# One-column sums of squared keys moved behind the first two groups of value tiles

**Profiler page.** How to read it: one execution, slowest core, us unless ns; L and a number is a source line. 1 busy time by engine, 2 the same in 40 slices (tenths; PEclk the granted TensorE clock), 3 DMA queues, 4 the chain that set the end, 5 groups by cost and what they waited for, 6 DMA issues and landing times.

```text
span 729.9 us, 10186 instructions
## 1 busy us (share of the span) xinstructions
PE 682.6 (94%) x3474; PEld 514.1 (70%) x3474; DVE 536.8 (74%) x827; ACT 296.9 (41%) x559; POOL 334.7 (46%) x211
## 2 busy tenths in 40 slices
PE   7979899999999999999999999899888988999997
PEld 4476765867667586675856578787744667999997
DVE  2898879798797978979699745456656736766764
ACT  1633333607245071542704122155123643555552
POOL 0482394866938579394872212053100302553540
PEclk8989999999999999999999999999999999999999
DMA  9500000000000000000233090510520011344400
GB/s 323 209 0 2 1 14 2 1 0 2 14 0 0 0 13 1 0 0 0 70 161 129 1 388 1 231 58 0 196 107 1 0 40 50 131 174 158 143 20 14
DMA packets 12078, 48.49 MB, mean 66 GB/s; under 512 B 1808, under 2 KB 2064, under 8 KB 10768
## 3 DMA queue, kind: packets, MB, share of 16 engines
q1 hardware_dynamic: 10896, 46.34, 17.0%
q10 hardware_dynamic: 1152, 1.77, 0.7%
HBM read 47.84 MB, written 0.26 MB: 66 GB/s over the span
## 4 chain that ended last, share of the span: by engine, by line
PE 76%; DVE 15%; issue 4%; ACT 2%; DMA 1%; POOL 1%; DVEq 0%; SPq 0%; ACTq 0%
PE ps L1298 13%; PE ps L1277 9%; PE ps L1259 6%; PE ps L1475 6%; PE ps L1477 5%; PE ps L1476 5%; PE ps L1413 4%; PE ps L1290 4%; PE ps L1291 4%; PE ps L1292 4%; PE ps L1244 2%; PE ps L1458 2%; PE ps L1379 2%; PE ps L1281 2%; DVE M L836 2%
## 5 line engine op out<-in xcount | busy, mean ns | idle before, releaser
L411 POOL TENSOR_TENSOR psums<-psums,S 128x512 f32<-128x512 f32 x104 | 148.9, 1432 | 9.1
L1298 PE MATMUL ps<-S,V 128*128 128x512 f32 x256 | 128.8, 594 | 1.4 <-ACT S L533 1.4
L846 DVE SCALAR_TENSOR_TENSOR S<-ps,krstd,maskT 128x512 f32<-128x512 f32 x128 | 93.4, 740 | 28.6 <-POOL krstd L390 24.1
L836 DVE TENSOR_TENSOR M<-M,S 128x512 f32<-128x512 f32 x112 | 104.5, 933 | 0.4
L1290 PE MATMUL ps<-QH,KH 128*128 (+1 forms) x128 | 97.0, 758 | 1.5 <-DVE S L846 1.5
L1277 PE MATMUL ps<-wkv,ctxT 128*128 128x128 f32 x512 | 86.6, 297 | 0.2 <-ACT K L515 0.2
L419 POOL TENSOR_TENSOR KL<-K,KH 128x512 fp32r<-128x512 f32 x32 | 49.0, 1536 | 80.7 <-ACT K L515 80.7
L872 DVE TENSOR_TENSOR S<-S,ps 128x512 f32<-128x512 f32 x128 | 77.2, 681 | 10.4 <-PE ps L1311 10.4
L470 POOL TENSOR_TENSOR guL<-gu,guH 128x1408 fp32r<-128x1408 f32 x16 | 51.5, 3217 | 64.4 <-ACT guH L655 64.4
L533 ACT ACTIVATE S<-S 128x512 f32<-128x512 f32 x128 | 71.4, 622 | 6.8 <-DVE S L872 6.8
L1277 PEld LDWEIGHTS ps<-wkv,ctxT 128*128 128x128 f32 x512 | 68.8, 195 | 1.5 <-ACT K L515 1.0
(11 more groups left out here) (242 smaller groups left out, 1400.3 us busy)
## 6 DMA issues: line engine op xcount, KB each, us to landing
gu<-in_gu SPq DMA_DIRECT2D x16, 704.0 KB, 4.3
w<-in_w SPq DMA_DIRECT2D x1, 4608.0 KB, 13.9
dn<-in_down SPq DMA_DIRECT2D x12, 384.0 KB, 3.3
ctxT<-in_ctxT SPq DMA_DIRECT2D x8, 512.0 KB, 13.2
wo<-in_wo SPq DMA_DIRECT2D x2, 2048.0 KB, 10.7
d<-in_d SPq DMA_DIRECT2D x1, 2304.0 KB, 19.8
wq<-in_wq SPq DMA_DIRECT2D x4, 512.0 KB, 10.6
wsw<-in_wsw SPq DMA_DIRECT2D x1, 2048.0 KB, 7.4
```

What stands on the lines that cost most here:

```text
L411: nc.gpsimd.tensor_tensor(psums[b][:], S[:, 0, :] if j == 1 else psums[b][:], S[:, j, :], ALU.add).then_inc(psum_step, 1)
L836: nc.vector.tensor_tensor(M[:], S[:, 0, :] if j == 1 else M[:], S[:, j, :], ALU.max).then_inc(max_step, 1)
L846: nc.vector.scalar_tensor_tensor(out=S[:, j, :].rearrange("p (h q) -> p h q", h=GH), in0=SC[j % 3][:].rearrange("p (h q) -> p h q", h=GH), ...
L1298: last = mm(PO[:], V[b][:, j, :], S[:, j, :], start=(j == 0), stop=(j == NT - 1))
```

**Old kernel.**

| what | before |
|---|---|
| median of 3 runs | 729.89 us |
| the profiled execution: its time, its span | 731.7 us, 729.9 us |
| TensorE, VectorE, GpSimd, ScalarE busy | 94%, 74%, 46%, 41% of the span |
| sums of squared keys (L1281), matmul records | 256, median 231 ns |
| VectorE idle at the first scaled score (L846), waiting for krstd | 24.1 us in 6 waits |
| VectorE idle at kvar (L830), waiting for the sums (L1281) | 5.7 us in 6 waits |
| evictions of the four value groups of one step (L521) start at | 130.25, 132.93, 135.60, 138.28 us |
| TensorE clock granted, 131.00 to 137.67 us | 1.00 |

**Task.**

```python
var = jnp.mean(xf * xf, axis=-1, keepdims=True)          # _rmsnorm, over the 128 channels
return (xf * jax.lax.rsqrt(var + eps)).astype(x.dtype) * w
...
k = _rmsnorm(ctx @ Wk + bk, kn_w)
v = ctx @ Wv + bv
out = softmax(q @ k.T * 128 ** -0.5 + mask) @ v @ Wo
```

**Modification.** All 16 sums stay. The sums of tiles 0 to 7 stand behind the first group of value tiles, those of tiles 8 to 15 behind the second, and the signal ksum_done is given behind the second eight. VectorE forms kvar behind the twelfth of 16 subtractions of the maxima instead of behind the last. The next key and value weights are loaded when the last value group is done, by v_done.

```diff
             with sp.Fori(0, NKV - 1) as i:
-                sp.wait_ge(ksum_done, 2 * i + 2)
+                sp.wait_ge(v_done, 2 * NC * i + 2 * NC)
...
-            sp.wait_ge(ksum_done, NG)
+            sp.wait_ge(v_done, NC * NG)
...
-                    subtract_maxima(n + 1, 1 - b, range(NT))
+                    subtract_maxima(n + 1, 1 - b, range(12))
                 if keys:
                     key_vars(n + 2, b)
+                if scores:
+                    subtract_maxima(n + 1, 1 - b, range(12, NT))
...
-                        if j == 4 * t + 3:
-                            last.then_inc(v_done, 1)
-                        last = mm(MISC[:, j:j + 1], K2[:, j * P:(j + 1) * P], ones[:, 0:1], start=True, stop=True)
-                last.then_inc(ksum_done, 1)
+                    last.then_inc(v_done, 1)
+                    if t < 2:
+
+                        pe.wait_ge(k_ready, NC * g + 2 * t + 2)
+                        for j in range(8 * t, 8 * t + 8):
+                            last = mm(MISC[:, j:j + 1], K2[:, j * P:(j + 1) * P], ones[:, 0:1], start=True, stop=True)
+                        if t == 1:
+                            last.then_inc(ksum_done, 1)
```

**Effect.** New time over old: 1.0053, so slower.

The kernel takes 733.67 us (729.88 to 735.84, 20 runs) where the kernel before takes 729.85 us (20 runs): 1.0053 times, 95% interval 1.0039 to 1.0066. It is slower by half a per cent, 3.8 us. The profiled execution has a span of 732.7 us beside 729.9 us before.

What follows compares the result with a forecast made beforehand. The prediction took TensorE to bound the attention, busy without a gap through the steps. To 729.9 us it added 6 us of TensorE standing still, about 1.0 us in each of six steps: 736 us, between 730.5 and 740.

Steps and rivals of the forecast that it cites:

- Grouping the sums gives TensorE nothing back and may cost up to 0.5 us a step.: TensorE's sums among value tiles: 0.22 us each singly, at most 0.25 us in runs of eight; up to 0.5 us a step.
- The earlier kvar brings nothing by itself.: GpSimd adds probabilities without a gap to 139.49 us and only then makes krstd, so an earlier kvar from VectorE gains nothing.
- Five more sums ahead of the third group make krstd about 1.0 us late.: Third value group ends 1.1 to 1.25 us later; about 0.2 us of slack leaves krstd some 1.0 us late.
- TensorE stands still about 1.0 us in each of six steps, 6 us in all.: TensorE's fourth score tile waits for its bank about 1.0 us in six steps: 6 us, less what noise hides.
- The other side: Running sums cheaper, third group less late: 0.03 us saved on each of 128 sums, 726 us; faster by over 0.5%: chance 0.08.

**Why the prediction was right, and which term was too large.**

The prediction was slower, 736 us, with a range of 730.5 to 740; measured were 733.67 us. The direction and the mechanism held: a wait for the key norm, made late by the sums. The size was 6 us for a measured 3.8: the wait's price in a step was taken too high, and a gain in the opening was left out.

**The main cause.** The change puts all 16 one-column sums ahead of the third value group, where eleven stood. ScalarE therefore evicts that group later, and the exponentials of tiles 5 and 6, GpSimd's additions of these tiles and the key norm krstd behind them slip by 1.09 us. VectorE cannot scale the first score tile, and the first weight load of TensorE's fourth score tile waits 1.17 to 1.38 us for its bank in each of six steps, where it waited 0.24 to 0.29; a step takes 45.15 us instead of 44.35. With krstd made two additions earlier on GpSimd, and all else as in the changed kernel, a step took 44.36 us and the kernel 729.46 us, the time of the kernel before.

**Step by step.**

- *Grouping the sums gives TensorE nothing back and may cost up to 0.5 us a step.* It gives nothing and costs nothing: the stretch of values and sums takes 10.72 us with single sums and with runs of eight. Sixteen weight loads of a run take 1.87 us with the last one's 0.19, so they start 0.112 us apart, 0.22 us a sum. The bound taken from eight two-column matmuls, 0.25 us, was too high. The Trainium skill, page "TensorE: Matmul & The Clock Gate", section "LDWEIGHTS (loading the stationary operand)", gives a load the columns of its weights divided by 1.2, in ns; for 128 columns that would be 107 ns, an estimate by that page. The distance of 112 ns between the starts of two loads in the trace is within 5% of it; the record of one load alone is 192 ns long.
- *The earlier kvar brings nothing by itself.* Right. With the sums moved and kvar left behind all 16 subtractions the kernel took 733.93 us, 1.0056 times before. In the changed kernel kvar was ready at 133.4 us and GpSimd reached krstd at 138.83 us. The Trainium skill says on the page "PSUM — Partial Sum Buffer", section "Engine vs sequencer instructions", that the queues of ScalarE, VectorE and GpSimd are strictly first in, first out; by that rule an operand that is ready 5.4 us early moves nothing while additions stand ahead of it, and the trace agrees.
- *Five more sums ahead of the third group make krstd about 1.0 us late.* Right: 1.09 us by the trace. With the same two runs of eight sums moved behind the third and fourth value group, krstd started 12.34 us behind the spreading of the maxima instead of 13.88, and a step was back at 44.35 us.
- *TensorE stands still about 1.0 us in each of six steps, 6 us in all.* This is the term that was mis-sized: 0.80 us a step. The weight load did wait 1.09 us longer (1.33 instead of 0.24 us in the step from 125 us on), but the load behind it then closed up: it follows by 0.10 us (142.75 to 142.85), where it followed by 0.43 us before (143.41 to 143.84). So about 0.3 us of the wait cost nothing. By the matmul records, whose ends are modelled, the value matmuls ahead still ran until 142.25 us and TensorE was idle for 0.50 us only. Five steps cost 4.0 us and the sixth about 0.7.
- *Left out: the opening.* The prediction put its gain at nothing, without a reason. The spreading of the first maxima starts at 81.61 us instead of 83.02. Of these 1.41 us, 0.74 stood already at the first key products (25.70 instead of 26.44), ahead of anything that the change touches; 0.67 us lie behind it, where sums moved into time in which TensorE waits for the queries (5.22 us idle before, 3.43 after). The same 0.67 us show in two other profiled executions with these sums early in the opening: 55.91 and 55.92 us from the first key products to this spreading, 56.58 before. The first step behind it is 0.34 us shorter too in this execution, at a granted clock of 1.00 from 80 to 90 us. That is not shown to come from the change: with the same TensorE program and only kvar put back behind all subtractions the clock there was 0.72 and 0.94, and the first step took 43.68 us, exactly as before. So 4.7 us of steps less 0.7 to 1.0 us leaves 3.7 to 4.0 us, beside 3.8 us between the medians (2.8 to 4.8 by the interval).

**The other side**, sums cheaper by 0.03 us each and a time of 726 us, fell with the first point: both stretches take 10.72 us.

**What stays open.** When the sums were late in the opening as well, the kernel stayed 1.0032 times before though its steps were as short as before; with early sums in the opening alone it came to 0.9995 times. By the profiled executions the opening with late sums took 102.84 us from the first key products to the steady steps, 3.06 us more than with early sums and 2.58 us more than before. About half of the 3.06 us lies ahead of the first maxima; the other half lies in a step at a lower granted clock (0.52 instead of 0.72, then 0.80 instead of 0.94). That the clock caused that half is not shown, and neither is what sets the clock there.

**What to carry to other kernels.**

In this kernel, moving small work on the engine that is always busy cost that engine nothing (10.72 us either way), but it moved every signal behind that work; follow the signal that is now late through the queues of the other engines, down to the first buffer that the busy engine needs back. A value that is ready early helped nothing while its consumer was still busy with earlier work (5.4 us here). And a longer wait of a weight load need not be lost whole: 1.09 us more of it made a step 0.80 us longer.

**What was not expected of the hardware.**

The granted clock of the opening differs between executions with the same TensorE program: from 80 to 85 us it was 1.00 in the changed kernel and 0.72 in the one that differs from it only in VectorE's order, both behind a wait of 0.36 us for the transposes of the maxima. The kernel before had 0.87 behind a wait of 1.25 us, and the kernel with all sums late 0.52 behind 2.04 us. So the length of that wait alone does not give the clock. Whole runs of the kernel before spread over 725.56 to 732.11 us, and those with a higher mean clock are the shorter ones: 725.56 us at 0.988, 732.11 us at 0.979.
